# One projection per head with an exchange of even and odd rows, in the attention of a vision-transformer layer

**Profile.** One profiled execution on the slowest core, in us unless ns is written; L12 is line 12 of the kernel. 1 busy time (PEld: TensorE's weight loads), 2 busy tenths in 40 slices (PEclk: granted clock), 3 DMA queues, 4 the chain that ended last, 5 costly groups with the idle time before them and its releaser, 6 DMA issues.

```text
span 290.2 us, 4974 instructions
## 1 busy us (share of the span) xinstructions
PE 246.7 (85%) x2048; PEld 141.3 (49%) x2048; DVE 109.6 (38%) x241; ACT 69.5 (24%) x136; POOL 68.5 (24%) x79
## 2 busy tenths in 40 slices
PE   0388997999999999999999798989686589489974
PEld 0366553656666665455752444453162155065452
DVE  2778579499966403535630221120020023020012
ACT  4762661403336443322131101010100100000100
POOL 8152587879931300110305000000000000000000
PEclk9999999999999999999999999999699799689999
DMA  6999430000000599911709999999999999999922
GB/s 221 422 407 410 163 155 2 0 3 2 0 2 0 190 416 411 400 66 15 282 2 323 413 364 384 408 379 407 392 407 401 380 407 403 379 404 412 387 84 90
DMA packets 19748, 75.39 MB, mean 260 GB/s; under 512 B 976, under 2 KB 1776, under 8 KB 19472
## 3 DMA queue, kind: packets, MB, share of 16 engines
q1 hardware_dynamic: 19248, 74.72, 66.7%
q10 hardware_dynamic: 480, 0.39, 0.4%
HBM read 74.06 MB, written 0.66 MB: 257 GB/s over the span
## 4 chain that ended last, share of the span: by engine, by line
PE 43%; DMA 27%; SPq 11%; DVE 9%; POOL 4%; issue 3%; ACT 2%; DVEq 0%; POOLq 0%
DMA w_ring<-in_w 25%; PE psum L858 6%; SPq L274 5%; PE psum L795 5%; PE psum L1103 4%; SPq L287 3%; PE psum L849 3%; PE psum L872 3%; PE psum L1133 3%; PE psum L712 3%; DMA tab<-in_tables 2%; DVE w_ring L1276 2%; PE psum L1041 2%; PE psum L816 2%; SPq L279 2%
## 5 line engine op out<-in xcount | busy, mean ns | idle before, releaser
L1103 PE MATMUL psum<-w_ring,r_av 128*32 128x512 f32 x256 | 34.8, 678 | 13.5 <-DMA w_ring<-in_w 13.5
L1518 DVE COPY r_p<-psum 128x512 f32<-128x512 f32 x16 | 11.1, 691 | 82.8 <-PE psum L1124 82.8
L690 ACT ACTIVATE r_p<-psum 128x512 f32<-128x512 f32 x16 | 9.4, 597 | 114.3 <-PE psum L1103 107.2
L1133 PE MATMUL psum<-w_ring,r_p 128*32 128x256 f32 x512 | 30.0, 381 | 1.2 <-DMA w_ring<-in_w 1.2
L712 PE MATMUL psum<-tab 128*128 128x256 f32 x96 | 27.4, 422 | 0.2 <-DVE r_ot L1276 0.2
L1103 PEld LDWEIGHTS psum<-w_ring,r_av 128*32 128x32 f32 x256 | 7.7, 117 | 35.1 <-issue 19.5
L712 PEld LDWEIGHTS psum<-tab 128*128 128x128 f32 x96 | 18.7, 209 | 11.3 <-issue 8.4
L1133 PEld LDWEIGHTS psum<-w_ring,r_p 128*32 128x32 f32 x512 | 16.0, 109 | 14.0 <-issue 5.5
L1276 DVE TENSOR_TENSOR w_ring<-psum,tab 128x592 f32<-128x592 f32 x24 | 18.2, 770 | 8.6 <-PE psum L795 8.5
L795 PE MATMUL psum<-w_ring 128*64 128x296 f32 x128 | 19.3, 422 | 1.9 <-DVE w_ring L1276 1.9
L858 PE MATMUL psum<-r_ot,r_av 128*128 128x296 f32 x64 | 19.7, 435 | 0.4 <-ACT r_ot L589 0.4
(11 more groups left out here) (168 smaller groups left out, 333.6 us busy)
## 6 DMA issues: line engine op xcount, KB each, us to landing
w_ring<-in_w SPq DMA_DIRECT2D x27, 2048.0 KB, 22.7
w_ring<-in_w SPq DMA_DIRECT2D x4, 1536.0 KB, 19.0
w_ring<-in_w SPq DMA_DIRECT2D x4, 512.0 KB, 11.0
r_z<-in_w SPq DMA_DIRECT2D x1, 2048.0 KB, 7.6
r_av<-in_x SPq DMA_DIRECT2D x4, 384.0 KB, 4.7
w_ring<-in_wup SPq DMA_DIRECT2D x1, 1536.0 KB, 10.8
r_av<-in_wvo SPq DMA_DIRECT2D x1, 1536.0 KB, 6.5
w_ring<-in_tokw SPq DMA_DIRECT2D x1, 768.0 KB, 7.3
```

Source lines behind the costliest of these rows:

```text
L1103: last = mm(bank[b0 + n][32 * j:32 * j + 32, :], stage[:, g, 128 * c + 32 * j:128 * c + 32 * j + 32], w1_ring[:, GE * g + j, c * HID + n * ...
L1133: last = mm(bank[3][32 * j:32 * j + 32, 0:D], hT[:, k, 32 * j:32 * j + 32], w2_ring[:, GE * g + j, k * D:(k + 1) * D], start=False, stop=( ...
L1518: v.tensor_copy(hT[:, 4 * k:4 * k + 4, :].rearrange("p k n -> p (k n)"), bank[2][:, :]).then_inc(s_the, 1)
```

**Starting point.**

| | before |
|---|---|
| time, median of 3 runs | 292.89 us (291.3 to 293.16) |
| time of the profiled execution | 292.05 us |
| its span in the trace | 290.2 us |
| TensorE busy | 246.7 us (85%) |
| VectorE busy | 109.6 us (38%) |
| ScalarE busy | 69.5 us (24%) |
| GpSimd busy | 68.5 us (24%) |
| moved by DMA | 75.39 MB, mean 260 GB/s |

**Task.**

```python
q = (c_q @ w_up_q.T).reshape(b, s, H, DH).transpose(0, 2, 1, 3)
k = (c_kv @ w_up_k.T).reshape(b, s, H, DH).transpose(0, 2, 1, 3)
# rotation, on q and on k, over all 64 features of a head
e, o = xr[..., 0::2], xr[..., 1::2]
rot = jnp.stack([e * cos - o * sin, e * sin + o * cos], axis=-1).reshape(xr.shape)
...
scores = jnp.einsum('bhqd,bhkd->bhqk', q, k) * scale
attn = jax.nn.softmax(scores, axis=-1)
out = jnp.einsum('bhqk,bhkd->bhqd', attn, v)
```

**Modification.** Each pair of heads is projected once, all 128 rows in one product for q and one for k. ScalarE copies both out of PSUM into one of six buffers in SBUF. Two transfers inside SBUF put the even rows at the odd ones' places of a second half of the buffer and the reverse; VectorE multiplies both halves of the buffer in place by the table, whose rows are reordered to match, and GpSimd adds them into `rot` in one instruction for q and k. The zeros and the block-diagonal k go; scores multiply 64-row tiles, one per head. The remaining second-half pairs (5 to 7) move behind the first half's softmax on VectorE and GpSimd, and the first value products come before the second half's first scores on TensorE. Some filler products (`keep_busy`) are added and others dropped.

```diff
@@ -107,18 +108,16 @@
         plus_magic = tab[:, T_CONST + 2:T_CONST + 3]
         own_block = tab[:, T_BLK:T_BLK + 4]
 
-        k_bd = [scr1[:, 4736 * h:4736 * (h + 1)].rearrange("p (m i n) -> p m i n", m=NM, i=2) for h in range(2)]
+        rot = [scr1[:, 4736 * h:4736 * (h + 1)].rearrange("p (m u n) -> p m u n", m=NM, u=2) for h in range(2)]
         junk = scr1[:, 9472:9472 + DIN]
-        wuq_sb = scr2[:, 0:H * 96].rearrange("p (m i n) -> p m i n", m=NM, i=2)
-        wuk_sb = scr2[:, 1536:1536 + H * 96].rearrange("p (m i n) -> p m i n", m=NM, i=2)
-        q_rot = [scr2[:, 3072 + 2368 * h:3072 + 2368 * (h + 1)].rearrange("p (m n) -> p m n", m=NM) for h in range(2)]
+        wuq_sb = scr2[:, 0:H * DH].rearrange("p (m n) -> p m n", m=NM)
+        wuk_sb = scr2[:, H * DH:2 * H * DH].rearrange("p (m n) -> p m n", m=NM)
+        turns = [scr2[:, lo:lo + 4 * HN].rearrange("p (j n) -> p j n", j=2)
+                 for lo in (2048, 3232, 4416, 5600, 7808, 8992)]
         tokw_sb = scr2[:, 5440:5440 + KC * D]
         tokw_q = scr2[:, 6976:6976 + KC * D // 2].bitcast(bf16).rearrange("p (c n) -> p c n", c=KC)
         tokw_r = scr2[:, 7808:7808 + KC * D // 2].bitcast(bf16)
-        products = [scr2[:, 7808:7808 + 2 * HN], scr2[:, 8400:8400 + 2 * HN], scr2[:, 9584:9584 + 2 * HN], r_ot[:, :]]
-        products = [a.rearrange("p (j n) -> p j n", j=2) for a in products]
-        rope = [products[0:2], products[2:4]]
-        cq = scr2[:, 8992:8992 + B * S]
...
@@ -290,10 +281,16 @@
                 for c in range(2):
                     load(0, 0, c, 0, SCRATCH)
 
+            for n in range(2 * NM):
+                sp.wait_ge(s_raw, n + 1)
+                slot = turns[n % TURNS]
+                for h in range(2):
+                    sp.dma_start(slot[1 - h:128:2, 1, :], slot[h:128:2, 0, :]).then_inc(s_swap[n % TURNS], 16)
+
             sp.wait_ge(s_xq, 4)
             sp.dma_start(r_av[:, :], wvo).then_inc(s_av, 16)
...
             pool.memset(pm_w[:, :], 0.0).then_inc(s_pool0, 1)
             pool.memset(ckv[:, 0:12, S:64], 0.0).then_inc(s_pool0, 1)
 
             def rotate(half, m):
 
                 n = half * NM + m
-                if n == NM:
-                    pool.wait_ge(s_proj, TD)
                 if n:
-                    pool.wait_ge(s_rot, rotated(n - 1))
-                a, b = rope[n % 2][0][:, 0, :], rope[n % 2][0][:, 1, :]
-                pool.wait_ge(s_prod, 2 * n + 1)
-                pool.tensor_tensor(q_rot[half][:, m, :], a, b, ALU.add).then_inc(s_rot, 1)
-                a, b = rope[n % 2][1][:, 0, :], rope[n % 2][1][:, 1, :]
-                pool.wait_ge(s_prod, 2 * n + 2)
-                for i in range(2 - half * (m % 2)):
-                    if i:
-                        pool.wait_ge(s_rot, rotated(n) - 1)
-                    p = slice(64 * i, 64 * i + 64)
-                    pool.tensor_tensor(k_bd[half][p, m, i, :], a[p, :], b[p, :], ALU.add).then_inc(s_rot, 1)
+                    pool.wait_ge(s_rot, n)
+                pool.wait_ge(s_prod, n + 1)
+                a, b = (turns[n % TURNS][:, j, :].rearrange("p (u n) -> p u n", u=2) for j in range(2))
+                pool.tensor_tensor(rot[half][:, m, :, :], a, b, ALU.add).then_inc(s_rot, 1)
 
             def normalise(t):
                 pool.wait_ge(s_rs, t + 1)
...
             rsqrt(3, xr_s[:, 3:5], xv[:, 3:5])
             for m in range(NM):
                 rotate(0, m)
-                if m == 3:
-                    pool.wait_ge(s_rot, rotated(3))
+                if m == 2:
+                    pool.wait_ge(s_rot, 3)
                     rsqrt(4, rr[:, 6:10], vars2[:, 6:10])
             rotate(1, 0)
             for t in range(4):
-                rotate(1, 2 * t + 1)
-                pool.wait_ge(s_rot, rotated(NM + 2 * t + 1))
+                rotate(1, t + 1)
+                pool.wait_ge(s_rot, NM + t + 2)
                 normalise(t)
-                if t < 3:
-                    rotate(1, 2 * t + 2)
+            for m in range(5, NM):
+                rotate(1, m)
+            pool.wait_ge(s_rot, 2 * NM)
 
             for t in range(4, NT):
                 normalise(t)
...
@@ -514,6 +494,15 @@
                 act.wait_ge(s_c, 2 * half + 1)
                 act.activation(cq[:, half * HN:(half + 1) * HN], bank[6][:, 0:HN], ACT.Copy).then_inc(s_ce, 1)
 
+            def up_out(half, m):
+
+                n = half * NM + m
+                act.wait_ge(s_up, n + 1)
+                if n >= TURNS:
+                    act.wait_ge(s_rot, n - TURNS + 1)
+                act.activation(turns[n % TURNS][:, 0, :].rearrange("p (u n) -> p u n", u=2),
+                               psum[:, 2 * (n % 2):2 * (n % 2) + 2, 0:HN], ACT.Copy).then_inc(s_raw, 1)
+
             def ckv_copies(half):
...
@@ -776,47 +783,40 @@
                         last = tr(bank[4 + g][0:ROWS, b * 128:(b + 1) * 128], ckv[:, n, :], ident[:, :])
                     last.then_inc(s_ct, 1)
 
-            def up(half, m):
+            def up(half, m, fill=0):
+                n = half * NM + m
+                if n == 0:
+                    pe.wait_ge(s_wup, 16)
+                    pe.wait_ge(s_wm, 1)
+                if n >= 2:
+                    pe.wait_ge(s_raw, n - 1)
+                keep_busy(fill, 2 * (n % 2))
                 for u, w in enumerate((wuq_sb, wuk_sb)):
-                    n = (half * NM + m) * 2 + u
-                    if n == 0:
-                        pe.wait_ge(s_wup, 16)
-                        pe.wait_ge(s_wm, 1)
                     if m == 0:
                         if u and not half:
                             pe.wait_ge(s_cd, 1)
                         else:
                             pe.wait_ge(s_ce, 2 * half + u + 1)
-                    if n >= 2:
-                        pe.wait_ge(s_prod, n - 1)
                     rhs = ckv[:, half * HB:(half + 1) * HB, 0:S] if u else cq[:, half * HN:(half + 1) * HN]
-                    for j in range(2):
-                        for i in range(2):
-                            last = mm(bank[2 * u + j][64 * i:64 * i + 64, 0:HN], w[:, m, i, 32 * j:32 * j + 64], rhs,
-                                      start=True, stop=True)
-                    last.then_inc(s_up, 1)
+                    last = mm(bank[2 * (n % 2) + u][:, 0:HN], w[:, m, :], rhs, start=True, stop=True)
+                last.then_inc(s_up, 1)
 
             def scores(t):
                 half = t // 4
-                pe.wait_ge(s_rot, rotated((half + 1) * NM - 1))
-                if half:
-                    pe.wait_ge(s_rotd, NM // 2)
-                    pe.wait_ge(s_kbz1, 2)
-                else:
-                    pe.wait_ge(s_kbz, 2)
+                pe.wait_ge(s_rot, (half + 1) * NM)
                 if t == 0:
                     pe.wait_ge(s_cte, 2)
                 if t >= 1:
                     pe.wait_ge(s_sub, t)
-                for g in range(2):
-                    for mq in range(4):
-                        for i in range(2):
-                            b = 2 * (t % 4) + i
-                            m = 4 * g + mq
-                            last = mm(bank[4 + g][64 * i:64 * i + S, mq * 2 * S:(mq + 1) * 2 * S],
-                                      q_rot[half][:, m, b * S:(b + 1) * S], k_bd[half][:, m, :, b * S:(b + 1) * S],
+                for m in range(NM):
+                    for i in range(2):
+                        b = 2 * (t % 4) + i
+                        for par in range(2):
+                            r = slice(64 * par, 64 * par + 64)
+                            last = mm(bank[4 + par][64 * i:64 * i + S, m * S:(m + 1) * S],
+                                      rot[half][r, m, 0, b * S:(b + 1) * S], rot[half][r, m, 1, b * S:(b + 1) * S],
                                       start=True, stop=True)
-                    last.then_inc(s_sc, 1)
+                last.then_inc(s_sc, 1)
 
             def turn_probs(t):
                 pe.wait_ge(s_pn, t + 1)
...
@@ -833,11 +833,12 @@
 
             def values(half, b):
 
+                if b % 2 == 0:
+                    pe.wait_ge(s_pte, 8 * half + b + 2)
                 if b == 0:
-                    pe.wait_ge(s_pte, 8 * (half + 1))
                     pe.wait_ge(s_cte, 2 * (half + 1))
                     if half == 0:
-                        pe.wait_ge(s_prod, 4 * NM)
+                        pe.wait_ge(s_raw, 2 * NM)
                     else:
...
@@ -977,25 +978,23 @@
             turn_ckv(0)
 
             up(1, 0)
+            up(1, 1)
+            pe.wait_ge(s_raw, NM + 1)
+            keep_busy(6, 0)
             for t in range(4):
                 scores(t)
-                up(1, 2 * t + 1)
+                up(1, 2 + t, fill=2)
                 if t >= 1:
                     turn_probs(t - 1)
-                if t < 3:
-                    up(1, 2 * t + 2)
-
-            pe.wait_ge(s_prod, 4 * NM)
-            keep_busy(3, 0)
+            up(1, 6, fill=2)
```

(142 more changed lines are left out.)

**Estimate beforehand.** Before the expert products, VectorE, GpSimd and softmax work were taken to bound the attention, not TensorE; values 10 to 11 us early, less about 2 us given back, made a gain of 8: 285 us, between 279 and 292.

**After the run.** Change in run time: +5.5%.

| | before | after |
|---|---|---|
| time, median | 292.1 us (291.26 to 293.16) | 307.88 us (306.52 to 310.57) |
| ratio to before, 95% interval | | 1.055 (1.046 to 1.064) |
| time of the profiled execution | 292.05 us | 306.52 us |
| its span | 290.2 us | 304.7 us |
| first score tile starts | 57.16 us | 65.44 us |

A forecast was written before the change was run, and what follows sets the result against it.

The forecast's parts named there:

- One add per pair in about 1.3 us beside one product in about 1.3: Rotation: one GpSimd add for q and k about 1.3 us, not 2.4; one VectorE product about 1.3, not two of 0.77.
- Scores start near 53 us instead of 57: Attention's start on TensorE: the first score product was to start near 53 us instead of 57.16.
- The exchange takes 3 to 4 us and hides behind six buffers: Rotation's row exchange: 3 to 4 us of latency with its two issues, hidden behind six buffers except at the first pair.
- Four rounds of 4.3 us: First half's attention: four rounds of shift, one product and row sums, some 4.3 us each, bring the values to about 74.
- The second half's scores give back about 2 us: Second half's scores wait for the three remaining rotations; one more score block falls among value products: about 2 us lost.
- Projections halve or better, but fills replace part of them: TensorE's q and k projections: their work halves or better, but filler products replace part of it; no size in us given.
- What moves the first expert products moves the end by as much: Tail from 149.65 us, against weight transfers: bringing the first expert products forward brings the end forward by about as much.
- The way to a slower kernel that the forecast named: Exchanges from one queue take 3 us per pair, not overlapping: scores near 60, about 297 us; slower by over 1%: 0.1.

**Why the prediction was wrong.**

The forecast was 285 us, 8 us less than before; the changed kernel took 307.88 us, against 292.1. The second tokens, spoken of below, are the last two token tiles, which are quantised and normalised while the first half of q and k is rotated.

- **The main cause.** Two delays in the rotation of q and k, about half of the loss each when they are taken away in this order. First, the table product now reads both operands from SBUF, and such a product and GpSimd's instructions don't run side by side. With the exchange left out the kernel took 308.56 us; with the products reading PSUM besides, 301.27 us, 7.3 us less, and every add fell to 1.43 to 1.47 us from up to 2.49. Second, the rotation's new work stands in front of the second tokens (copies on ScalarE, products ahead of their norms on VectorE) and of the first score tile (filler, a copy behind other work). With that order mended as well (four copies moved to VectorE, the norms earlier, the late copy earlier, the filler dropped), the exchange still left out, the kernel took 293.65 us, another 7.6 us less and 0.6% above the kernel before. With the order mended alone, exchange and products from SBUF kept, it took 303.48 us: 4.4 us less, because the adds then stood in line instead.
- **One add per pair in about 1.3 us beside one product in about 1.3.** This step failed: it put the cost of running side by side at nothing. The sizes were fair for an engine that works alone (1.44 and 1.39 us), but they were taken as running side by side because the old ones did: 0.80 to 0.87 us for every add, beside products of 0.77 us. Those read the projection from PSUM. The Trainium skill, SBUF — State Buffer, section "Who interferes with whom", states that a VectorE instruction with two SBUF inputs contends with a GpSimd instruction that reads SBUF, and that one with a single SBUF input, outside the faster two-port modes, doesn't. The traces agree: adds of up to 2.50 us beside products from SBUF, 1.47 us at most beside products from PSUM.
- **Scores start near 53 us instead of 57.** This step failed too, by 12.4 us: they started at 65.4 us. The forecast gives no sum for it, names the second tokens nowhere, and counts ScalarE's new copies (0.66 us each, forecast 0.75) at nothing in its sum. But the second tokens were turned at 42.8 us (before: 39.7), since ScalarE did four copies among their quantisation; their norms ended at 53.7 us (48.2), behind two products and beside adds; then came a late copy and 2.9 us of filler. Moving four copies to VectorE alone brought the first score tile to 62.1 us and the time to 303.26 us.
- **The exchange takes 3 to 4 us and hides behind six buffers.** Right as to the size: a transfer landed in a median of 2.1 us, and on the chain of waits a product started 2.6 to 4.7 us after its copy. It wasn't hidden: VectorE waited 15.2 us for transfers between 27 and 110 us. But leaving them out gained nothing (308.56 us against 307.88): the adds and normalisations beside the products took longer instead, an add 1.77 us in the mean, not 1.71, the longest normalisation 3.08 us, not 2.22. With the two delays mended, the exchange's cost wasn't tried.
- **Four rounds of 4.3 us.** About right: the first half's score tiles came at 65.4, 68.3, 73.3 and 77.4 us. The first value product came at 88.3 us, 22.8 us after the first score tile; the forecast allowed 21 us (53 to 74), of which the four rounds make only 17, and it doesn't say what the other 4 are.
- **The second half's scores give back about 2 us.** Too small: the last three adds took 6.55 us, not 4.3, and the second half's scores came 28.5 us after the first ones, against 23.4 before the change. With nearly all of the add left out they came 24.1 us after.
- **Projections halve or better, but fills replace part of them.** True, and worth nothing by itself: TensorE's spare time became waiting, and after 8.5 us with 3.35 us of work the granted clock was 0.53 (1.00 is 2.4 GHz) for 19 us, near the lower level of 1.2 GHz. Filler in five gaps took the time to 303.26 us, so the halved clock may have a part in the loss; but with both delays mended the loss was gone although the clock still averaged 0.73 from 83 to 113 us.
- **What moves the first expert products moves the end by as much.** Right: they came 14.9 us later, the span grew by 14.5. (The 48.55 us of weight loads that the forecast read as one piece are two transfers.)
- **The way to a slower kernel that the forecast named**, exchanges of 3 us a pair that set the pace, wasn't the cause, as the run without them shows; another one was.

**What to carry to other kernels.**

Before two engines' times are set side by side, look at where each instruction reads: here a product moved from PSUM to SBUF cost GpSimd its turn, and an add of 1.44 us then took 2.5 to 5. When the engine that set the pace is unloaded, list the other chains that were hidden under it, and what the change puts in front of them, before counting the gain. A wait on the chain isn't a gain until it is taken out: here removing the transfers gave nothing.

**What the runs showed of the hardware that was not expected.**

A GpSimd add that had to wait didn't get its turn between VectorE products that followed each other closely: beside four products in 5.29 us, one add of 1.44 us took 5.04 us. Small instructions suffer alike: the second tokens' inverse square roots, four columns on GpSimd, took 2.03 us beside products from SBUF and 1.02 us beside products from PSUM. A VectorE instruction with one tile in SBUF wasn't free of it either: the second tokens' norms (128x256, one tile and one number per row) took up to 1.59 us beside adds in the changed kernel, up to 0.92 us beside the shorter adds of the kernel before, and 0.41 us alone. The exchange itself is quick: two transfers of 148 KB a pair, each landing in a median of 2.1 us.
